# Key and query stacks in the place of spent weights, queries sent straight, early heads' sums in three groups

## The diff under test

In the first stage `ks`, `qs` and `v_all` lie where `wk`, `wq` and others lay, so they can be cleared and most of the keys loaded during step 3. The core's own rows are gathered turned (`feat_own`); the queries of the last step are projected, split and sent from one on-chip place to another ahead of the keys, and the last waits on stores leave the stage. The first input comes in two halves on two queues, and ScalarE starts its first function behind the two vectors that it needs. The first head's raw scores run over the first 1024 keys of all four tiles and then over the others. The early heads' outputs are loaded and summed by GpSimd in three groups. In the experts the own rows are turned back ahead of the router and doubled on ScalarE, 0.3 goes into the routing weights, and the doubled input is the start of the sum. The constants of the experts are loaded in step 1, and the splits of their weights come one head later.

```diff
@@ first stage, SyncE: the end
-            for g in range(STEPS + 1):
-                if g < STEPS - 1:
-                    store_values(g)
-                sp.wait_ge(parts_ready, g + 1)
...
+            def load_keys(steps, cols):
+                sp.wait_ge(parts_stored, 16 * steps)
+                for h in range(KEY_SETS):
+                    sp.wait_ge(hand.k_minus, h + 1)
+                    done = hand.last_keys_ld if h == 0 and cols.start else hand.stack_ld[h]
+                    sp.dma_start(key_rows(ks, h, cols), stacked_keys(scratch, h, cols)).then_inc(done, 16)
+            for g in range(STEPS - 1):
+                if g == STEPS - 2:
+                    load_keys(g, slice(0, g * ST))
+                store_values(g)
+                sp.wait_ge(parts_ready, g + 1)
+                store_keys(g)
+            load_keys(STEPS - 1, slice((STEPS - 2) * ST, (STEPS - 1) * ST))
+            sp.wait_ge(hand.q_clear, 1)
+            for j in range(PARTS):
+                sp.wait_ge(q_made, MADE[j])
+                sp.dma_start(qs[j * PARTS * KPH:(j + 1) * PARTS * KPH, 0, :], parts[1][0:KPH, j, :].rearrange(
+                    "d (o s) -> d o s", o=1).broadcast_to([KPH, PARTS, ST])).then_inc(hand.stack_ld[0], 16)
+            for j in range(PARTS):
+                sp.dma_start(scratch["q"][:, j, :, :], parts[1][:, j, :]).then_inc(hand.queries_stored, 16)
+            sp.wait_ge(k_made, MADE[-1])
+            store_keys(STEPS - 1)
             store_values(STEPS - 1)
-            sp.wait_ge(parts_stored, 16 * (PARTS * STEPS + 1))
-            sp.wait_ge(v_stored, 16 * STEPS)
@@ first stage, GpSimd, in step 3
+            def clear_stacks():
+                pool.wait_ge(rstd_ready[2], STEPS - 1)
+                pool.wait_ge(k_full, STEPS * PAIRS)
+                for h in range(KEY_SETS):
+                    pool.memset(ks[64:ROWS, h, :].bitcast(F32), TWO_MINUS_ONES).then_inc(hand.k_minus, 1)
...
+                pool.memset(v_all[:, :, :, :], 1.0).then_inc(hand.v_set, 1)
@@ first stage, ScalarE: the start
-            s.wait_ge(small_ld, SMALL)
+            s.wait_ge(gain_ld, 32)
+            s.activation(first_exp[:, :], ln1g[:, :], ACT.Exp)
...
+            s.wait_ge(small_ld, SMALL)
             for g in range(STEPS):
                 body(g, g == 0, g == STEPS - 1)
@@ first stage, TensorE: the end
-            for c in range(DC):
-                turn_norm(2, STEPS - 1, c, x3)
-            pe.wait_ge(own_added, STEPS)
-            for c in range(DC):
-                turn_norm(3, 0, c, x3_own)
-            next_keys(STEPS - 1, STEPS * 8)
-            own_queries()
-            next_values(STEPS - 1)
+            own_queries_early()
+            turn_last()
+            own_queries()
+            project(A[0][:, :], lambda c: kw[:, c, :], lambda c: feat3[:, c, :], proj_full)
+            last_values()
@@ softmax stage, TensorE: the raw scores
+                h, tile, half = place_of(unit)
+                quarter = 2 * half + part
+                if k % RAWS == 0:
+                    pe.wait_ge(stack_ld[h], stack_loads(h))
+                if k == RAWS // 2:
+                    pe.wait_ge(hand.last_keys_ld, 16 * 2)
@@ softmax stage, GpSimd
-            pool.memset(v_all[:, :, :, :], 1.0).then_inc(v_set, 1)
+            pool.wait_ge(hand.v_stored, 16 * STEPS)
             pool.dma_start(v_in, scratch["v"]).then_inc(v_ld, 16)
...
+                if g in LOADED_BEHIND:
+                    load_outputs(LOADED_BEHIND.index(g))
+                if g - 1 in LOADED_BEHIND:
+                    add_outputs(LOADED_BEHIND.index(g - 1), g + 1)
+            load_outputs(len(EARLY_GROUPS) - 1)
+            add_outputs(len(EARLY_GROUPS) - 1, GROUPS)
+            def add_outputs(i, split):
...
+                for n, sums in enumerate((den, num)):
+                    for k in range(2):
+                        pool.tensor_tensor(sums[rows, k, :], sums[rows, k, :], sums[rows, k + 2, :], ALU.add).then_inc(early_added, 1)
...
+                    pool.tensor_tensor(sums[rows, 0, :], sums[rows, 0, :], sums[rows, 1, :], ALU.add).then_inc(early_added, 1)
@@ experts
-                    own.mark(v.tensor_tensor(weight[:, :, k], best[:, :, k], weight_sum[:, :], ALU.mult))
+                    own.mark(v.scalar_tensor_tensor(weight[:, :, k], best[:, :, k], 0.3, weight_sum[:, :], ALU.mult, ALU.mult))
-                    i = v.tensor_scalar(moe[:, t, :], H2[t][:, 0:D], comb[:, t, 0:1], None, ALU.mult)
+                    i = v.scalar_tensor_tensor(moe[:, t, :], H2[t][:, 0:D], comb[:, t, 0:1], twice[:, t, :],
+                                               ALU.mult, ALU.add)
-                step(v.tensor_tensor(x3[:, :, :], x3[:, :, :], x3[:, :, :], ALU.add))
-                step(v.scalar_tensor_tensor(res[:, t, :], moe[:, t, :], 0.3, x3[:, t, :], ALU.mult, ALU.add))
-                step(v.bn_stats(stats[:, t, :], res[:, t, :]))
+                step(v.bn_stats(stats[:, t, :], moe[:, t, :]))
+                turn_own()
                 pe.wait_ge(acc_taken, DC)
```

More of the change, by code:

```diff
@@ L53, in mark, with __init__, sem, query_rows @@
         instruction.then_inc(self.sem, 1)
-def linear_attention_stage(nc, a, scratch, x3_own):
+class Handover:
+    def __init__(self, nc, ctx):
+        def sem(name):
+            return ctx.enter_context(nc.semaphore(name))
+        self.feat_own = ctx.enter_context(nc.sbuf_tensor("feat_own", [P, DC, ST], F32))
+        with (
+            nc.sbuf_tensor("ks", [P, KEY_SETS, T], BF16) as self.ks,
+            nc.sbuf_tensor("qs", [P, KEY_SETS, ST], BF16) as self.qs,
+            nc.sbuf_tensor("v_all", [P, T // P, H, VW], F32) as self.v_all,
+        ):
+            pass
+        shared = ctx.enter_context(nc.sbuf_tensor("shared", [P, 2, 2, DC, H * DH], F32R))
+        self.wk, self.wq = shared[:, 0, :, :, :], shared[:, 1, :, :, :]
+        self.h1 = shared[:, :, :, :, :].rearrange("p a m c n -> p (a m c n)").rearrange(
+            "p (b m j s) -> p b m j s", b=2, m=2, j=EC)
+        self.k_minus, self.q_clear, self.v_set = sem("k_minus"), sem("q_clear"), sem("v_set")
+        self.parts_stored, self.v_stored, self.v2_taken = sem("parts_stored"), sem("v_stored"), sem("v2_taken")
+        self.stack_ld = [sem(f"stack_ld{h}") for h in range(H)]
+        self.last_keys_ld = sem("last_keys_ld")
+        self.queries_stored = sem("queries_stored")
+def query_rows(qs, h):
+    return qs[0:STACK, h % KEY_SETS, :]
+def key_rows(ks, h, cols):
+    return ks[0:STACK, h % KEY_SETS, cols]
+def stacked_keys(scratch, h, cols):
+    return scratch["k"][h * KPH:(h + 1) * KPH, :, cols].rearrange("d i t -> (d i) t").rearrange("(o r) t -> o r t", o=1)\
+        .broadcast_to([PARTS, PARTS * KPH, cols.stop - cols.start])
+def linear_attention_stage(nc, a, scratch, hand, ec):
     ctx = ExitStack()
@@ L71, in sem @@
             return ctx.enter_context(nc.semaphore(name))
-        wk, wq, wv = (sb(n, [P, 2, DC, H * DH], F32R) for n in ("wk", "wq", "wv"))
+        wk, wq, feat_own, ks, qs, v_all = hand.wk, hand.wq, hand.feat_own, hand.ks, hand.qs, hand.v_all
+        wv = sb("wv", [P, 2, DC, H * DH], F32R)
         wf1 = sb("wf1", [P, 2, DC, DF], F32R)
@@ L154, in linear_attention_stage @@
         small_ld = sem("small_ld")
-        x_ld, x_norm_ld, x_first_ld = sem("x_ld"), sem("x_norm_ld"), sem("x_first_ld")
+        x_ld, x_norm_ld = sem("x_ld"), sem("x_norm_ld")
+        x_first_ld = [sem(f"x_first_ld{i}") for i in range(2)]
+        gain_ld = sem("gain_ld")
         made = sem("made")
@@ L181, in linear_attention_stage @@
         skip_ready = sem("skip_ready")
-        parts_stored, v_stored = sem("parts_stored"), sem("v_stored")
+        parts_stored, v_stored = hand.parts_stored, hand.v_stored
+        own_early, own_scaled = sem("own_early"), sem("own_scaled")
+        last_taken = [sem(f"last_taken{c}") for c in range(DC)]
+        q_made, k_made = sem("q_made"), sem("k_made")
+        MADE = (1, 3, 4)
+        LAST_TURN = KQ
+        LAST_V = NUM[0]
         U_USES = 3 * NT
         FFN = [bank[:, 0:D] for bank in (NUM[0], NUM[1], U, TR)]
-        SMALL = 16 * 8
+        SMALL = 16 * 6
         K_EARLY = 5
@@ L295, in body @@
                     root(0, g + 1)
+                else:
+                    clear_stacks()
+                if g == 1:
+                    experts_constants(pool, a, ec)
                 root1(1, slice(0, NT - 1), 2 * g + 1)
@@ L343, in statistics @@
                 for t in range(NT):
+                    if k == 0 and g == 0 and t % 2 == 0:
+                        v.wait_ge(x_first_ld[t // 2], 16)
                     own.mark(v.bn_stats(stats[:, t, :], src(t)))
@@ L436, in split_first @@
                 v.wait_ge(proj_taken, g + 1)
[L437 to L440, removed]
+                if g:
+                    v.wait_ge(parts_stored, 16 * g)
+                own.mark(v.tensor_copy(parts[0][:, 0, :], proj[:, 0, :]))
                 v.wait_ge(dve, own.n)
```

(152 more changed lines are left out.)

110 lines of the change are left out of this document (48 added, 62 removed).

## What the kernel has to compute

```python
def linear_attention(x, Wq, Wk, Wv, Wo):        # causal, 16 heads of 64
    Q, K, V = phi(x @ Wq), phi(x @ Wk), x @ Wv  # phi = elu + 1
    S, z = cumsum(K V^T), cumsum(K)             # over the rows
    return (Q S / max(Q z, 1e-6)) @ Wo
x = L0_attn_x                                   # (2, 2048, 256)
y = x + linear_attention(layernorm(x) * g1 + b1, ...)
y = y + gelu((layernorm(y) * g2 + b2) @ Wf1) @ Wf2
x = layernorm(x + y)
# second block: softmax attention, 16 heads with keys and values of 8, then 8 experts
Q, K, V = x @ q_w + q_b, x @ k_w + k_b, x @ v_w + v_b
ao = softmax(Q[..., :8] K^T / sqrt(8)) V
mla = ao @ o_w + o_b                            # ao has 128 columns that are not zero
probs = softmax(mla @ router_w + router_b)      # the best two of 8, weights normalised
h1 = gelu(mla @ w1[e] + b1[e]); h2 = h1 @ w2[e] + b2[e]
x = layernorm(x + x + 0.3 * sum_e combine[e] * h2[e])
```

## Where the time went without the edit

| | |
|---|---|
| median of 3 runs | 880.29 us (876.86 to 883.37) |
| profiled execution, its own time | 883.12 us |
| its span, slowest of 8 cores | 881.4 us (871.8 to 881.4) |
| TensorE busy | 803.1 us, 91% |
| VectorE busy | 510.4 us, 58% |
| ScalarE busy | 356.2 us, 40% |
| GpSimd busy | 163.7 us, 19% |

### Profiler output for the unedited kernel

How to read it: one execution, slowest core, us unless ns; L and a number is a source line. 1 busy time by engine, 2 the same in 40 slices (tenths; PEclk the granted TensorE clock), 3 DMA queues, 4 the chain that set the end, 5 groups by cost and what they waited for, 6 DMA issues and landing times. The chain is left out here.

```text
span 881.4 us, 13447 instructions; the slowest of 8 cores (871.8 to 881.4 us)
## 1 busy us (share of the span) xinstructions
PE 803.1 (91%) x5316; PEld 569.6 (65%) x5316; DVE 510.4 (58%) x959; ACT 356.2 (40%) x604; POOL 163.7 (19%) x241
## 2 busy tenths in 40 slices
PE   0899999999999999999999873789999999799896
PEld 0688878888888888888888751112222222288796
DVE  3743555554564554565444545768888885375456
ACT  1542144512263322445122210247777778432121
POOL 2551020000020000200000103477883000100001
PEclk9999999999999999999999986579999999889999
DMA  6410001000020000010000004443331110300000
GB/s 203 105 58 15 1 3 46 1 1 1 14 67 1 1 1 2 15 41 1 1 1 1 20 12 144 27 151 103 119 134 41 42 41 12 80 1 1 0 2 24
DMA packets 20506, 33.78 MB, mean 38 GB/s; under 512 B 7884, under 2 KB 13668, under 8 KB 20092
## 3 DMA queue, kind: packets, MB, share of 16 engines
q1 hardware_dynamic: 14108, 16.42, 6.6%
q0 software_dynamic: 4672, 16.44, 6.5%
q10 hardware_dynamic: 1664, 0.07, 0.1%
HBM read 28.30 MB, written 4.57 MB: 37 GB/s over the span
## 5 line engine op out<-in xcount | busy, mean ns | idle before, releaser
L1277 DVE TENSOR_REDUCE tops<-raw 128x1 f32<-128x1024 f32 x128 | 152.0, 1219 | 43.4 <-PE raw L1374 43.2
L1356 ACT ACTIVATE pt<-shifted 128x512 f32<-128x512 f32 x242 | 132.5, 598 | 68.2 <-PE shifted L1402 67.5
L1374 PE MATMUL raw<-ks,qs 96*128 96x512 bf16 x256 | 96.3, 419 | 16.7 <-DMA ks<-k_parts 12.7
L1402 PE MATMUL shifted<-qs,ks 96*128 96x512 bf16 x242 | 94.7, 398 | 1.8 <-DMA qs<-top_rows 1.2
L1402 PEld LDWEIGHTS shifted<-qs,ks 96*128 96x128 bf16 x242 | 23.2, 99 | 99.7 <-ACT pt L1356 71.3
L841 PE MATMUL num_den<-vt,work 128*128 128x65 f32 x512 | 71.1, 262 | 0.0
L1413 PE MATMUL av<-pt,v_all 128*9 128x512 f32 x512 | 69.4, 615 | 0.1
L841 PEld LDWEIGHTS num_den<-vt,work 128*128 128x128 f32 x512 | 67.4, 192 | 0.0
L731 PE MATMUL upd<-wo,work 128*128 128x256 f32 x256 | 58.0, 379 | 0.8 <-ACT work L655 0.8
L838 PE MATMUL num_den<-state,qT 128*128 128x130 f32 x256 | 55.4, 298 | 1.1 <-ACT work L674 1.1
L392 DVE TENSOR_TENSOR work<-kq,causal 128x512 f32<-128x512 f32 x64 | 41.1, 684 | 20.9 <-PE kq L802 20.9
(11 more groups left out here) (222 smaller groups left out, 1415.0 us busy)
## 6 DMA issues: line engine op xcount, KB each, us to landing
w_in<-in_L_ffn_w POOLq DMA_DIRECT2D x16, 512.0 KB, 5.1
ks<-k_parts SPq DMA_DIRECT2D x16, 288.0 KB
x<-in_x POOLq DMA_DIRECT2D x4, 512.0 KB, 4.5
x<-in_L_attn_Wf POOLq DMA_DIRECT2D x4, 512.0 KB, 4.3
x_norm<-in_x POOLq DMA_DIRECT2D x3, 512.0 KB, 5.1
k_parts<-parts SPq DMA_DIRECT2D x12, 128.0 KB, 2.3
qs<-q_parts SPq DMA_DIRECT2D x16, 72.0 KB
kT<-in_L_attn_Wk SPq DMA_DIRECT2D x1, 1024.0 KB, 9.3
```

The source lines that it names most:

```text
L1277: v.tensor_reduce(tops[:, tile // NT % 2, tile % NT, half:half + 1], S1[half][:, :], axis=AX.X, op=ALU.max)\
L1356: s.activation(pt[:, r % (2 * PARTIALS), :], score_bank(r), ACT.Exp, scale=KPH ** -0.5).then_inc(exp_done, 1)
L1374: last = pe.matmul(S1[unit % 2][:, part * 512:(part + 1) * 512], qs[0:ROWS, h % KEY_SETS, tile * P:(tile + 1) * P], ks[0:ROWS, h % KEY_SET ...
L1402: pe.matmul(score_bank(r), ks[0:ROWS, h % KEY_SETS, c * P:(c + 1) * P], qs[0:ROWS, h % KEY_SETS, :], start=True, stop=True).then_inc(shift ...
```

## A guess before measuring

TensorE was the engine to follow at four places: start -4.5, hand-over -10, end of attention 0, experts -0.5 us. Their sum of -15 gave 865 us, range 857 to 872.

## Timing with the edit

The kernel now needs 1.1% more time.

The changed kernel takes 891.46 us (median of 5; the kernel before 882.68 in the same comparison), a ratio of 1.0114 with a 95% interval of 1.0085 to 1.0143: it is slower by 1.1%. The forecast of 865 us was wrong in size and in direction.

What follows compares the result with a forecast made beforehand.

Steps and rivals of the forecast that it cites:

- the start: Kernel start: ScalarE waits only for the two first-norm vectors, so first features come near 14 us, not 18.70: -4.5 us.
- the hand-over: Last normalisation to first raw score: queries first, clears and most key loads in step 3, no store waits: -10 us.
- the end of the attention: Early heads' product after the last head: six small GpSimd sums behind the last group's load still lead to it: 0.
- the experts: Last stage: eight transposes cost about 1 us, perhaps 1.5 comes back from doubling and sums leaving the tail: -0.5 us.
- its rival: Heads: values reloaded through GpSimd and early heads' serial sums cost 10 us each, 885 us; slower by over 1%: 0.03.
- the last quarter of the keys: Hand-over: asked for only after four maxima, some 5 us later, and should be there.

## Review

### Why the prediction was wrong

**The main cause.** The change also exchanged the layouts of the key and query parts. The key stack of a head, 288 KB, had been copied as 24 rows with three copies of each; it became three copies of a block of 24 rows. It then moves at 60 to 100 GB/s over 1 to 2 tenths of the 16 DMA engines and lands 6 to 7 us after its issue, where it took under 4 at up to 307 GB/s. A set of the stack is refilled when a head ends, and its raw scores and the row maxima in the queue behind it (3 KB) are needed some 5 us later, so nearly every head waits: 11 waits of 19.5 us together on one core, for one of 1.2. With the layouts alone put back the kernel took 872.3 and 872.6 us for 891.5, and the stretch from the first to the 14th head 161.4 us for 182.6; with the layouts alone put into the kernel before it took 900.9 us for 881.4, and the stretch 170.8 us for 154.5. What the exchange gave the changed kernel was 1.8 us at the hand-over: 13.4 us to the first raw score with it, 15.2 without.

The Trainium skill, in the page "DMA: Bandwidth & Descriptors", section "Rules for kernel authors", says that an outermost count below 16, such as a leading broadcast of some copies, confines a copy to at most that many engines. By that rule three blocks run on at most three of the 16, and the trace agrees: three of the stack's 4 KB packets are under way during nine tenths of that copy, where up to 13 were before.

**The second cause.** The early heads' outputs, loaded in groups between the heads, hold up the stacks of the next head: with the layouts back, 1 MB asked for by GpSimd took 13.1 us to land and TensorE waited 6.31 us in that one head, with products at 0.60 to 0.63 us for 0.38 until 6 us after the wait. That it is the loads and not the sums is read from this trace; no run parted the two. With the layouts back and one group behind the last head, the stretch was 154.3 us, that of the kernel before, and the kernel took 868.4 and 870.4 us. Taken out in this order, the layouts give 21.2 of the 28.1 us lost among the heads and the groups 7.1. With the groups taken out first it is 12.7 for the groups and 15.6 for the layouts: the two causes overlap. The head that meets the second group's load took 18.2 to 20.1 us with both, and at most 13.1 with either alone (cores 2 to 7).

**The step that failed.** The sum was made of four places, the start, the hand-over, the end of the attention and the experts, and held the heads between them for unchanged. It had no term for them, although the change rewrote the loads that every head waits for; that stretch measured 28.1 us more. Delays of the heads stood only in its rival, from other causes. The copies' bytes are the same as before, and the forecast did not ask about the order of their counts.

Point by point:

- *First features 4.5 us earlier, since ScalarE no longer waits for the value bias.* On the cores read it was 5.0 us (18.70 to 13.66). But the cores start unevenly: the first product stood at 19.5 to 23.8 us on the eight cores before, and the median gained 2.5 us only. A term read from one core was taken for all.
- *Hand-over 10 us shorter.* Right: 11.5 us from the last normalisation to the first raw score, and 3.6 more up to the first head's stores. Only the last quarter of the keys, which was to be there when asked for, was not: TensorE waited 2.48 us for it at 536.62 on the profiled core.
- *End of the attention unchanged.* Mis-sized: 2.6 us longer. The last group's six sums run from 766.65 to 774.65 us one after another, 8.0 us for 16 rows as for 64, and hold up the reciprocal at 774.68 and with it the product at 778.07.
- *Experts 0.5 us shorter.* Mis-sized: 4.0 us shorter. On the profiled cores the transposes ahead of the router took 1.7 us, but the router's 16 products took 1.85 us for 3.58, at a granted clock of 1.00 for 0.50, and the tail behind the last product shrank by 2 us. The router's gain is again one of some cores: before, its products took 3.58 us on four of the eight and 1.95 on the others.
- *The rival: the values' reload and the serial sums hold the heads up by 10 us each, 885 us.* Near the measured time, for the wrong reasons: the copy of the values ended at 542.5, 0.2 us ahead of the first split of row maxima at 542.67, which waited for VectorE, and TensorE's waits among the heads were for loads.

With both causes taken out the kernel took 868.4 and 870.4 us, inside the forecast's range of 857 to 872, and some 5 us of that are its own later sums at the end. So the four places together were worth about what was foretold, but in part by luck: the start gave less than its term and the end of the attention cost what had been put at nothing, and the experts and the time behind the first raw score made up for both.

### What to carry to other kernels

Where a copy broadcasts, put the broadcast inside and the rows outside, and look at the busy share of the DMA engines while it runs, not only at its bytes. Where loads for the next stage are moved under a loop, ask what time each load of the loop has between its issue and its use: here some 5 us, so that 3 us more of one stack stopped TensorE in nearly every head, and 1 MB of other traffic in the head that met it. And price the loop between the places that a change is meant for, when its loads are rewritten.

### What the runs showed that had not been expected

- Moving the row maxima to the front of the queue took 19.5 us of waits away and gave nothing (891.3 and 896.4 us for 891.5): the next wait, 23.6 us for the stacks, stood right behind it. A large wait at one load isn't its worth.
- One wait of 6.31 us, with the layouts back, cost 8.9 us: its head took 20.5 us for 11.7. TensorE's granted clock in the 22 us around it was 0.77, where the kernel without either cause had 1.00, and the 512-column product went from 0.38 to 0.60 to 0.63 us, towards the lower of its two levels (1.2 GHz for 2.4), until 6 us later.
- The key and query projections, whose weights moved into one tensor with other places, took 396 ns (median) a product for 389. Over their 384 products that makes 2.7 us, the size of the start's gain. Whether the place is the reason was not tried.
